# The last tap of a depthwise convolution ahead of the softmax sums, and a low part of y that waits for it

### What is the reference?

```python
x = conv3x3_depthwise(x, kernel * mask_without_centre) + x      # x: (32, 56, 56, 128)
y = roll(_ln(x, norm1_w, norm1_b), (-3, -3))                     # shifted by 3
win = windows_7x7(y)                                             # 49 tokens each
q, k, v = (win @ qkv_w.T)                                        # 8 heads of 16
attn = softmax(q @ k.T * scale + bias + mask)
out = roll(unwindow((attn @ v) @ proj_w.T + proj_b), (3, 3))
x = x + out
z = _ln(x, norm2_w, norm2_b)
return x + gelu(z @ fc1_w.T + fc1_b) @ fc2_w.T + fc2_b
```

### What was edited?

On VectorE the last tap is issued ahead of the second half of the softmax sums, where it stood behind them. On GpSimd the low part of y of strip n also waits until the convolution of strip n + 2 is done (`conv_done` counts strips, so the value is n + 3, at most 32); the last tap in VectorE's same step is the one of strip n + 2.

```diff
             def low_1(n):
+                pool.wait_ge(conv_done, min(n + 3, STRIPS))
                 pool.wait_ge(y_hi, n + 1)
                 pool.tensor_tensor(y_r[:, n % YS, 1, :], y[:, n % YS, :], y_r[:, n % YS, 0, :].bitcast(F32), ALU.subtract).then_inc(y_lo, 1)
@@ step of VectorE
             def step(t):
                 on(tap_6, t - 14)
+                on(tap_7, t - 14)
                 on(sums_1, t - 18)
-                on(tap_7, t - 14)
                 on(inverses, t - 18)
                 on(attention, t - 19)
                 on(add_table, t - 17)
```

### What did one profiled run look like?

One profiled execution on the slowest core, in us unless ns is written; L12 is line 12 of the kernel. 1 busy time (PEld: TensorE's weight loads), 2 busy tenths in 40 slices (PEclk: granted clock), 3 DMA queues, 4 the chain that ended last, 5 costly groups with the idle time before them and its releaser, 6 DMA issues.

```text
span 547.0 us, 18844 instructions; the slowest of 8 cores (542.2 to 547.0 us)
## 1 busy us (share of the span) xinstructions
PE 473.1 (86%) x8280; PEld 366.0 (67%) x8280; DVE 494.1 (90%) x779; ACT 438.2 (80%) x785; POOL 273.1 (50%) x208
## 2 busy tenths in 40 slices
PE   7556768888888999888888999888888999899997
PEld 7245656766666777766666777766666677777765
DVE  7999999899999999899999999899999999677621
ACT  3334476788888889788888889788888889899895
POOL 4245565455555655554555655454555655444421
PEclk9677797799999999899999999899999999899999
DMA  7210111111121121121122212211111111111111
GB/s 182 52 45 2 42 41 43 42 54 24 41 60 56 58 57 57 56 57 28 36 59 56 58 56 58 57 56 30 35 58 37 37 37 37 37 37 37 39 50 44
DMA packets 19087, 26.63 MB, mean 49 GB/s; under 512 B 6283, under 2 KB 10558, under 8 KB 19006
## 3 DMA queue, kind: packets, MB, share of 16 engines
q1 hardware_dynamic: 19006, 25.43, 16.4%
HBM read 18.40 MB, written 6.95 MB: 46 GB/s over the span
## 4 chain that ended last, share of the span: by engine, by line
DVE 65%; PE 24%; issue 7%; ACT 3%; DMA 0%; DVEq 0%
DVE acc L733 16%; DVE soft L802 8%; DVE x L738 6%; DVE den L814 5%; PE ps_all L943 5%; DVE den L818 5%; DVE neg_max L810 4%; DVE v L791 4%; DVE y L783 3%; DVE attn L832 3%; DVE neg_max L807 2%; DVE z L845 2%; PE ps_all L970 1%; DVE inv_den L822 1%; DVE y_out L851 1%
## 5 line engine op out<-in xcount | busy, mean ns | idle before, releaser
L733 DVE SCALAR_TENSOR_TENSOR acc<-x_in,columns_sb,acc 128x392 f32<-128x392 f32 (+1 forms) x192 | 121.5, 659 | 0.3
L943 PEld LDWEIGHTS ps_all<-late_sb,prob 113*128 113x128 f32 x512 | 62.4, 150 | 39.5 <-DVE soft L802 17.2
L943 PE MATMUL ps_all<-late_sb,prob 113*128 113x113 f32 x512 | 76.3, 278 | 12.0 <-DVE soft L802 11.6
L427 POOL TENSOR_TENSOR y_r<-y,y_r 128x392 fp32r<-128x392 f32 x32 | 33.4, 1044 | 96.6 <-ACT y_r L522 96.6
L443 POOL TENSOR_TENSOR x_r<-x,x_r 128x392 fp32r<-128x392 f32 x32 | 40.5, 1265 | 73.7 <-ACT x_r L568 73.7
L437 POOL TENSOR_TENSOR soft<-soft,neg_max 128x784 f32<-128x784 f32 x32 | 57.3, 1792 | 29.6 <-DVE neg_max L810 29.3
L738 DVE SCALAR_TENSOR_TENSOR x<-x_in,columns_sb,acc 128x371 f32<-128x371 f32 (+2 forms) x72 | 63.4, 925 | 0.1
L433 POOL TENSOR_TENSOR soft<-soft,neg_max 128x784 f32<-128x784 f32 x32 | 57.4, 1793 | 9.3 <-DVE neg_max L807 7.8
L1029 PE MATMUL ps_all<-attn,late_sb 128*128 128x392 f32 x64 | 30.8, 564 | 32.8 <-DVE attn L832 32.8
L802 DVE TENSOR_TENSOR soft<-ps_all,table 128x1568 f32<-128x1568 f32 x32 | 57.0, 1783 | 1.8 <-PE ps_all L933 1.7
L423 POOL TENSOR_TENSOR x_r<-x,x_r 128x392 fp32r<-128x392 f32 x32 | 33.7, 1054 | 31.6 <-ACT x_r L506 31.6
(11 more groups left out here) (164 smaller groups left out, 1372.6 us busy)
## 6 DMA issues: line engine op xcount, KB each, us to landing
inv_wide<-rows_d SPq DMA_DIRECT2D x32, 256.0 KB
x_in<-in_x SPq DMA_DIRECT2D x28, 261.0 KB, 4.1
out_y<-y_out SPq DMA_DIRECT2D x32, 196.0 KB, 3.6
x_in<-in_x SPq DMA_DIRECT2D x4, 319.0 KB, 4.2
late_sb<-in_late SPq DMA_DIRECT2D x1, 640.0 KB, 6.3
rows_d<-inv_across SPq DMA_DIRECT2D x32, 16.0 KB
qkv_centre_sb<-in_qkv_centre SPq DMA_DIRECT2D x1, 256.0 KB, 5.1
wmask<-in_win_mask SPq DMA_DIRECT2D x1, 196.0 KB, 7.8
```

Source lines behind the costliest of these rows:

```text
L733: return dve.scalar_tensor_tensor(out=sums, in0=src(dy, dx), scalar=scale, in1=sums, op0=ALU.mult, op1=ALU.add)
L943: ins = pe.transpose(to[:, p * 128:p * 128 + QUERIES], prob[0:QUERIES, n % PROBS, m:m + 2, :].rearrange("q e k -> q (e k)"), ident[0:QUERI ...
```

### How long did it take before?

| what | before |
|---|---|
| median of 3 runs | 548.99 us (548.52 to 550.51) |
| the profiled execution | 548.79 us |
| span of its slowest core | 547.0 us (cores 542.2 to 547.0) |
| VectorE busy | 494.1 us, 90% |
| TensorE busy | 473.1 us, 86% |
| ScalarE busy | 438.2 us, 80% |
| GpSimd busy | 273.1 us, 50% |
| VectorE in the chain that ended last | 65% of the span |
| TensorE in that chain | 24% of the span |
| taps 1 to 6 (L733), x192 | 121.5 us, 659 ns each |
| last tap (L738), 72 pieces | 63.4 us |

### What did the forecast say?

The prediction took VectorE as the bound, busy 15.00 of a 15.14 us step; 1.50 us off it was taken as 1.04 us a step, times 27 steps 28 us, giving 521 us, 80% range 509 to 538.

### Faster or slower?

The edit saved 6.6% of the run time.

The changed kernel takes 0.9336 of the time before (95% interval 0.9308 to 0.9363): about 513.1 us against 549.6 us, 36 us less. Its plain median of four, 517.2 us, holds two runs in which one die ran at a lower clock (521.2 and 551.0 us); the two others gave 513.06 and 513.23 us. The forecast was 521 us, 509 to 538.

The account below looks back on a forecast made before the run.

Parts of the forecast that it names:

- The hold, read from the overlap: Last tap on VectorE: held while GpSimd's low parts use the same memory, 2.26 us against 0.76 us in the fill.
- The sums beside the low parts: Second softmax sums on VectorE: with one operand, they should keep their 0.96 us while running beside GpSimd's low parts.
- The forecast's way to a slower time: Any VectorE operation beside the low parts is held, about 553 us; slower by over 0.5% was given 0.04.
- GpSimd's wait costs nothing: GpSimd's first low part: ScalarE delivers y's high part at about 310.2, so waiting for the tap costs about nothing.
- 1.50 us off VectorE's 15.00, 13.5 us left in a step: VectorE in a middle step: the last tap falls from 2.26 to 0.76 us, leaving 13.5 us busy.
- 14.1 us a step, since three nearly full engines will not run without gaps: Middle step: VectorE, TensorE and ScalarE, nearly equal with fixed mutual orders, leave gaps; 14.1 us, 1.04 less.
- The waits of ScalarE and TensorE for the tap and for what comes behind it: Middle step: ScalarE's 1.25 us wait for the last tap and TensorE's 1.16 us for the attention product go.
- 27 x 1.04: Whole run: some 27 steps have the collision and each saves 1.04 us, together 28 us.

### Why was the prediction right, and where it was not?

**The main cause.** The kernel gained 36 us because VectorE's last tap (two tensors in SBUF) no longer runs at the same time as GpSimd's two low parts. In the kernel before, the tap took 2.26 us in a step of 15.14 us; in the changed one 0.76 us in a step of 13.87 us. With only the wait of GpSimd added and VectorE's order untouched, the tap took 0.75 us and the kernel 505.4 us. The wait alone brings more than the whole gain. A small part came on top at the ends of images: the steps behind the second and the third image's last strip gained 2.4 us each and not 1.27, where the granted clock had been 0.90 and was now 1.00.

**The hold, read from the overlap.** The prediction took the tap's extra 1.5 us as time in which GpSimd kept VectorE out. That held. Another tap, moved into the stretch of the low parts, grew from 0.62 to 1.07 us, and the low part that began behind it from 1.02 to 1.34 us. The Trainium skill says the same ("SBUF — State Buffer", section "Who interferes with whom"): a VectorE instruction with two inputs in SBUF contends with a GpSimd instruction that reads SBUF, a reduction does not, and whichever comes first keeps the other out. The traces agree in all three: taps held, the sums at 0.96 us beside a low part, and the low part stretched when the tap was first.

**The sums beside the low parts.** The prediction said that the softmax sums, a reduction of one tensor, keep their 0.96 us beside the low parts. In the kernel before, the two overlapped by 0.16 us only (310.30 to 310.46), so this was argued and not yet seen. In the changed kernel the sums ran beside the low part for 0.8 of their 0.96 us and kept that time; so did the addition of the table, out of PSUM and SBUF, at 1.78 us beside the low part of x0. The forecast's way to a slower time, in which any operation beside GpSimd is stretched, was therefore closed.

**GpSimd's wait costs nothing.** So said the prediction, and it was right: the first low part began 0.2 us after its high part was there, and from 100 to 425 us neither TensorE nor any other engine has a wait put down to GpSimd's low parts. In the kernel with the wait alone the same holds, though the low part began later, once the tap behind the sums was over.

**1.50 us off VectorE's 15.00, 13.5 us left in a step.** The 1.50 was right, the 13.5 was not: VectorE was busy 13.68 us. This is a step that missed. The new order puts the last tap right behind the tap whose sum it needs, and the reciprocal right behind the sums that it needs. In the kernel before, other work stood between them. The timeline before:

```profile
307.89 1.69 DVE L733 SCALAR_TENSOR_TENSOR acc<-x_in,columns_sb,acc 128x392 f32<-128x392 f32 x3
...
312.56 0.34 DVE L822 RECIPROCAL inv_den<-den 128x32 f32<-128x32 f32 x1
```

From the start of these three taps to that of the next operation (the sums at 309.50) it took 1.61 us before. It took 1.73 us with the last tap next (288.58 to 290.31). From the sums to the next operation it took 0.88 us before and 1.00 after. The two make 0.24 us a step, and the sum closes: 15.14 - 1.51 (from the tap's start to the next operation's, 2.18 to 0.67) + 0.24 = 13.87, as measured. So the reordering half of the change costs 8 us, 513.1 against 505.4 with the wait alone. Putting the reciprocal behind the attention product gave 507.4 us, 5.7 of these 8 us back. An ordinary step became 0.17 us shorter, 0.12 of it the removed start gap and 0.05 a shorter addition of the table, whose cause is open; 1.8 us went in one step at the end of the first image, at a granted clock of 1.00 instead of 0.89.

**14.1 us a step, since three nearly full engines will not run without gaps.** Too careful, and this is the term that was mis-sized: the step took 13.87 us. VectorE idled 0.2 us of it, where I had allowed 0.6; that VectorE was busy 0.18 us more than I took hid part of this. The waits of ScalarE and TensorE for the tap and for what comes behind it went, as forecast, and no wait of that size took their place. A step gained 1.27 us, not 1.04, and 27 x 1.27 would have given 34 us, where 27 x 1.04 had given 28. From the fourth strip's last tap to the last strip's, 28 intervals, the two traces differ by 35.1 us. The average of 1.25 each hides the spread: about 0.7 in each of the first four, 1.27 in an ordinary one, 2.4 in the two behind the second and the third image. So the step's size makes 6 of the 8 us from 521 to 513.

**Which half does it.** The prediction treated order and wait as one. The order alone gave 523.1 us: in ordinary steps the tap ends just as the low part begins. In the last strip of an image it has four pieces and was caught again, 2.61 us instead of 1.01. That, some steps in the fill, and a step at the end of the third image in which the granted clock was 0.90 and VectorE waited 1.6 us for TensorE, cost 10 us.

### What carries over to other kernels?

When an operation takes longer in the steady state than in the fill, look for what GpSimd does in that stretch. If the slow operation reads two tensors from SBUF, move the other engine's work by a wait rather than the bounding engine's order: here the wait alone gave 505.4 us, order and wait 513.1, the order alone 523.1. On a full VectorE, keep another operation between one that writes and the one that waits for it; here each pair next to each other cost 0.12 us a step. Expect an engine at 99% before to be at 99% after if its neighbours only waited for it.

### What did the runs show of the hardware that was not expected?

- An operation of VectorE that waits for the one right ahead of it starts about 0.12 us later than with another operation between: 1.73 against 1.61 us over three taps, 1.00 against 0.88 us over a reduction. Such a gap also stands ahead of the attention product, which does not need the operation right ahead of it, so that waiting for the neighbour is not its only cause. In the Trainium skill ("VectorE: DVE Perf Modes", section "The DRAIN you can't avoid") a semaphore after each of eight copies on VectorE costs nothing extra over one after the last; here the adjacent wait did, and the measurement decides for this kernel.
- Between GpSimd's two low parts, only a moment apart, a held tap got in: in the middle step of the kernel before the first low part ended at 311.32 us, the tap's last piece is in the trace from 311.65 on, and the second low part, begun at 311.28, took 1.32 us where it takes 1.02 alone. So the first piece seems to have run ahead of it, and the piece of 21 elements then took 0.99 us (mean over the middle of the run) against 0.23 after the change. The hold of 1.5 us came in two parts, one for each low part.
